# Tree attention: causal mask added by 32x32 tiles, and the first weighting of a query chunk placed behind both halves of a step's scores

## What was changed

The mask is held as four blocks of 128 query columns by 32 key rows, on 64 partitions. It is added by matmuls of 32 rows by 32 columns: those of a share's first bank use the first 32 rows of the array, those of the second bank the next 32, and the two heads of a pair follow each other for each block of keys. Steps with one share do this in two pairs of heads, one head to a bank. The count of matmuls is the same. Second, the weighting that opens a chunk (`w` is the step that is weighed) is issued behind the last share of the scores of the step at hand, and not behind the first.

```diff
--- before.py
+++ after.py
@@ -93,7 +93,7 @@
         core.identity = sb("identity", [P, P])
         core.identity16 = sb("identity16", [P, P], F16)
         core.ones = sb("ones", [P, P])
-        core.causal = sb("causal", [P, P], F16)
+        core.causal = sb("causal", [P, NT, P], F16)
         core.minus_half = sb("minus_half", [P, NT])
         core.eps = sb("eps", [P, NT])
         core.idle = sb("idle", [P, 2])
@@ -176,14 +176,17 @@
             pool.affine_select(out=core.identity[:], in_=core.identity[:], compare_op=ALU.not_equal, fill=1.0,
                                base=0, pattern=[[-1, P]], channel_multiplier=1).then_inc(made, 1)
 
-            pool.affine_select(out=core.causal[:], in_=core.causal[:], compare_op=ALU.is_ge, fill=CAUSAL,
-                               base=0, pattern=[[-1, P]], channel_multiplier=1).then_inc(made, 1)
+            for r in range(2):
+                rows = core.causal[32 * r:32 * r + 32]
+                pool.wait_ge(made, 8 + r)
+                pool.affine_select(out=rows, in_=rows, compare_op=ALU.is_ge, fill=CAUSAL, base=0,
+                                   pattern=[[-32, NT], [1, P]], channel_multiplier=-1).then_inc(made, 1)
 
         @block.vector
         def _(dve):
-            dve.wait_ge(made, 9)
+            dve.wait_ge(made, 10)
             nc.vector.tensor_copy(core.identity16[:], core.identity[:]).then_inc(made, 1)
-            dve.wait_ge(made, 10)
+            dve.wait_ge(made, 11)
 
 
 def after(eng, sem, count):
@@ -684,17 +687,23 @@
                     pe.wait_ge(loaded[qc], (j + 1) * (16 * LOADS))
                 pe.wait_ge(exped.sem, exped.part(j, shares_before(n) + u + 1 - HALVES))
                 to = places(n, u)
-                for h in heads_of(n, u):
-                    bank, at = columns(n, h)
-                    diagonal = kt >= NT * qc
-                    for k in range(0, P, 32):
-                        keys = (kt % NT) * P + k
-                        last = nc.tensor.matmul(to[k:k + 32, bank, at:at + CH - q0], keyT[:, kt // NT, h, keys:keys + 32],
-                                                queryT[:, qc, h, q0:CH], start=True, stop=not diagonal)
-                    if diagonal:
+                diagonal = kt >= NT * qc
+                heads = [h for h in heads_of(n, u)]
+                for pair in (heads[0::2], heads[1::2]) if shares(n) == 1 else (heads,):
+                    for h in pair:
+                        bank, at = columns(n, h)
                         for k in range(0, P, 32):
-                            last = nc.tensor.matmul(to[k:k + 32, bank, at:at + P], core.causal[:, k:k + 32],
-                                                    core.identity16[:], start=False, stop=True)
+                            keys = (kt % NT) * P + k
+                            last = nc.tensor.matmul(to[k:k + 32, bank, at:at + CH - q0],
+                                                    keyT[:, kt // NT, h, keys:keys + 32], queryT[:, qc, h, q0:CH],
+                                                    start=True, stop=not diagonal)
+                    for k in range(NT if diagonal else 0):
+                        for h in pair:
+                            bank, at = columns(n, h)
+                            rows = slice(32 * bank, 32 * bank + 32)
+                            last = nc.tensor.matmul(to[32 * k:32 * k + 32, bank, at:at + P],
+                                                    core.identity16[rows, 32 * bank:32 * bank + 32],
+                                                    core.causal[rows, k, :], start=False, stop=True)
                 last.then_inc(scored.sem, 1)
 
             def weigh(j, n):
@@ -723,14 +732,16 @@
 
             def at(j, n, more):
                 w = n - LAG
+                opens = w >= 0 and w % len(STEPS) in [0] + [last_of(qc) + 1 for qc in range(QC - 1)]
                 for u in range(shares(n % len(STEPS))):
                     if n < len(STEPS):
                         scores(j, n, u)
                     elif more:
                         scores(j + 1, n - len(STEPS), u)
-                    if u == 0 and 0 <= w < len(STEPS):
+                    here = u == (shares(n % len(STEPS)) - 1 if opens else 0)
+                    if here and 0 <= w < len(STEPS):
                         weigh(j, w)
-                    elif u == 0 and w >= len(STEPS) and more:
+                    elif here and w >= len(STEPS) and more:
                         weigh(j + 1, w - len(STEPS))
                 for g in range(len(SPANS)):
                     if n == start_of(g + 1) - 1 + DEN_LAG:
```

## The computation

```python
paths = jax.nn.sigmoid(x @ Wp + bp).reshape(Bc, Tc, H, Dt).transpose(0, 2, 1, 3)
pq = paths[:, :, :, None, :]
pk = paths[:, :, None, :, :]
agree = pq * pk + (1.0 - pq) * (1.0 - pk)
sim = jnp.cumprod(agree, axis=-1).sum(axis=-1) / Dt
causal_mask = jnp.triu(jnp.ones((Tc, Tc), dtype=bool), k=1)
sim = jnp.where(causal_mask[None, None], -jnp.inf, sim)
attn = jax.nn.softmax(sim, axis=-1)
ctx = jnp.einsum('bhqk,bhkd->bhqd', attn, V)
```

## The kernel as it stood

| | |
|---|---|
| time, median of 3 runs | 1646.01 us (1645.82 to 1647.03) |
| the profiled execution: its own time / its span | 1643.03 / 1641.2 us |
| mean granted TensorE clock | 0.981 |
| TensorE matmul busy | 1540.2 us (94%), x15800 |
| VectorE busy | 1331.1 us (81%) |
| ScalarE busy | 970.5 us (59%) |
| scores, line 692 | 335.5 us busy, x5120 |
| mask, line 696 | 103.9 us busy, x2048 |
| weighting, line 708 | 296.8 us busy, x2560 |
| exponentials, line 762 | 524.5 us busy, x576 |

### One profiled run, no edit

The page is one execution under the profiler, slowest core; times in us unless marked ns, Lnnn a source line. Parts: engine busy times, 40 slices in busy tenths (PEclk is TensorE's granted clock), DMA queues, the critical chain, the costliest instruction groups (busy, mean ns, idle before and its releaser), DMA issues. The chain is left out here.

```text
span 1641.2 us, 37996 instructions
## 1 busy us (share of the span) xinstructions
PE 1540.2 (94%) x15800; PEld 819.2 (50%) x15800; DVE 1331.1 (81%) x1488; ACT 970.5 (59%) x1140; POOL 261.6 (16%) x277
## 2 busy tenths in 40 slices
PE   8999799999999999996999999989999699999997
PEld 6777344445444444442555555545555244444443
DVE  2566599999999999996587887777877699999995
ACT  2222699999999999991443553445534354444452
POOL 0000000000000000000232132222232034444444
PEclk9999899999999999998999999999999899999999
DMA  6999924425163552501646366375410344444442
GB/s 203 243 240 228 229 55 106 101 65 122 41 141 73 146 111 56 137 24 57 165 134 175 102 170 174 84 157 156 125 40 1 114 105 116 115 115 115 113 108 74
DMA packets 319806, 198.50 MB, mean 121 GB/s; under 512 B 160011, under 2 KB 283275, under 8 KB 319653
## 3 DMA queue, kind: packets, MB, share of 16 engines
q1 hardware_dynamic: 319653, 196.28, 47.0%
HBM read 118.11 MB, written 42.47 MB: 98 GB/s over the span
## 5 line engine op out<-in xcount | busy, mean ns | idle before, releaser
L762 ACT ACTIVATE probs<-psum 128x1024 f32<-128x1024 f32 (+1 forms) x576 | 524.5, 1001 | 51.8 <-PE psum L696 24.1
L804 DVE TENSOR_TENSOR sums<-sums,probs 128x2048 f32<-128x2048 f32 (+2 forms) x224 | 414.5, 1850 | 20.8 <-ACT probs L762 0.9
L692 PE MATMUL psum<-queryT,keyT 128*32 128x512 f16 (+3 forms) x5120 | 335.5, 349 | 10.3 <-ACTq L42 9.8
L708 PE MATMUL psum<-probs,value 128*32 128x512 f32 (+3 forms) x2560 | 296.8, 530 | 15.4 <-ACT numer L767 13.7
L692 PEld LDWEIGHTS psum<-queryT,keyT 128*32 128x32 f16 x5120 | 156.0, 97 | 208.7 <-issue 123.2
L1518 PE MATMUL psum<-ternaryT,xqT 128*128 128x512 bf16 x1024 | 227.7, 381 | 15.4 <-DMA xqT<-xq 12.6
L1549 ACT ACTIVATE hid<-psum,undo 128x512 f32<-128x512 f32 x128 | 87.4, 684 | 156.6 <-PE psum L1518 156.6
L1518 PEld LDWEIGHTS psum<-ternaryT,xqT 128*128 128x128 bf16 x1024 | 100.3, 98 | 138.5 <-DMA xqT<-xq 13.4
L1260 POOL TENSOR_TENSOR rstd<-moments,eps 128x4 f32<-128x4 f32 x16 | 3.2, 198 | 880.8 <-DVE moments L1334 880.8
L332 PE MATMUL psum<-w_vz,xT 128*128 128x296 f32 x512 | 134.9, 418 | 0.0
L1179 PE MATMUL psum<-resT,xw_q 128*128 128x512 f32 x256 | 117.0, 612 | 12.7 <-ACT qT L1238 12.0
(11 more groups left out here) (110 smaller groups left out, 1898.7 us busy)
## 6 DMA issues: line engine op xcount, KB each, us to landing
keyT<-feat_d SPq DMA_DIRECT2D x128, 128.0 KB, 3.0
queryT<-feat_d SPq DMA_DIRECT2D x64, 256.0 KB, 4.6
v_d<-vs SPq DMA_DIRECT2D x32, 256.0 KB, 5.0
feat_d<-featT SPq DMA_DIRECT2D x8, 1024.0 KB, 4.5
value<-v_d SPq DMA_DIRECT2D x32, 256.0 KB, 5.7
ctxT_d<-numer SPq DMA_DIRECT2D x32, 256.0 KB
tree_ctxT<-ctxT_d SPq DMA_DIRECT2D x8, 1024.0 KB, 6.0
tree_inverse<-inverse_d SPq DMA_DIRECT2D x32, 256.0 KB, 8.2
```

What stands on the lines that cost most here:

```text
L692: last = nc.tensor.matmul(to[k:k + 32, bank, at:at + CH - q0], keyT[:, kt // NT, h, keys:keys + 32], queryT[:, qc, h, q0:CH], start=True, ...
L708: last = nc.tensor.matmul(psum[32 * h:32 * h + 32, NUM, q0:CH], value[:, kt // NT, kt % NT, 32 * h:32 * h + 32], probs[n % RING][:, h, q0:CH],
L762: nc.scalar.activation(into, heads, ACT.Exp, scale=1.0 / DEPTH).then_inc(exped.sem, 1)
L804: nc.vector.tensor_tensor(into[:, :, q0:CH], other[:, :, q0:CH], tile[:, :, q0:CH], ALU.add)\
```

## On the chip

The edit cost 1.5% of the run time.

The changed kernel takes 1669.91 us in the median of 4 runs (1662.62 to 1675.68), against 1645.91 us (1642.67 to 1647.03) for the kernel before: a ratio of 1.0147, with a 95% interval of 1.0101 to 1.0192. It is about 24 us slower. The profiled execution after took 1662.62 us with a span of 1660.8 us; it was the fastest of the four. Its span is 19.6 us longer than the one before (1641.2 us), less than the loss of the medians.

What follows compares the result with a forecast made beforehand. The prediction took three engines as nearly full in the tree attention, with VectorE capping the gain. The reordering's 3 to 4 us and the mask's 1 us came to 4.5 us off 1646.0, giving 1641.5 us, range 1635 to 1656.

Steps and rivals of the forecast that it cites:

- the later weighting: Tree attention, where a chunk opens: TensorE's score work moves into its 12.8 us wait for the numerators' copy; 3 to 4 us won.
- the mask's sum: Tree attention's diagonal steps: up to 15 us saved by heads running together, against 512 tile-shape changes; put at 1 us won.
- what a change between 128-row and 32-row tiles costs TensorE: Tree attention's mask: 512 changes, 64 an item over 8 items, at 0.03 us each, would eat the 15 us.
- the saving from heads that run side by side: Tree attention's mask: 512 quads take about 31 us; two heads in different array rows run together, saving up to 15 us.
- the strongest way to slower: Mask matmuls: the array empties at each shape change, up to 0.2 us, 100 us of TensorE, about half hidden; some 1680 us.
- VectorE caps the gain near 8 us: Tree attention: VectorE waits for ScalarE only 8.4 us, so mending every late score wins about 8 us before its adds set the pace.

## Looking back

### Why the prediction was wrong

I forecast 1641.5 us, a small gain from both halves of the change: 1 us from the mask and 3 to 4 us from the later weighting. The kernel took 1669.91 us, 24 us more than before. The step that failed is one term of the mask's sum: what a change between 128-row and 32-row tiles costs TensorE, 0.03 us in the forecast and 0.12 us measured.

**The main cause.** Each change of tile shape, in either direction, keeps the next matmul back by about 0.12 us, and there are 512 of them. With the mask's tiles 128 rows deep and every matmul in the same place, eight scores and eight masks of 128 columns take 0.22 us; with 32-row tiles they take 0.40 us. Of the 0.18 us lost per group, 0.12 us lie ahead of the mask and 0.12 us behind it (0.18 us to the next start, less the 0.06 us that eight small matmuls cost: with each small group issued twice the stretch took 0.24 us), and 0.055 us were won because the heads of two banks run side by side. There are 32 groups an item and 8 items: 256 x 0.18 = 46 us more of TensorE. Putting the 128-row tiles back took the kernel from 1.0147 to 0.9967 times the time before, and the stage from 584.7 to 554.8 us, so that 30 of the 46 us had reached the end. The rest seems to have been taken up where TensorE would have waited for ScalarE to free score banks: its weight loads waited 88.2 us for that with 128-row tiles and 62.4 us with the small ones. That this is where the other 16 us went is read from those two sums and was not tested by itself.

What the 0.12 us consist of is open. In the trace of the changed kernel the weight loads behind a change of shape start with their matmuls (564.80 and 564.81 us), while with 128-row tiles throughout they start 0.05 us ahead (561.78 and 561.83 us). So at a change the loads are no longer brought forward. How much of the 0.12 us is that, and how much the array running empty, no run separates.

**The term as I put it.** At 0.03 us a change the 512 changes cost 15 us, just enough to eat the saving from heads that run side by side. The saving was right: 256 x 0.055 = 14 us, against 15. The change costs 0.12 us, four times as much, 61 us in all. Nothing in the rows given with the forecast supported 0.03 us; it was a wish for balance.

**It could have been read beforehand.** The kernel before changes tile shape in its cross attention. These are the last matmul of one line and the first of the next, once without a change of shape (128 rows to 128 rows, all columns in use) and once with one (to 32 rows):

```profile
1004.84 0.59 PE L1145 MATMUL psum<-xw_o,tree_ctxT 128*128 128x512 f32 x1
1005.27 0.27 PE L1189 MATMUL psum<-identity,soft 128*77 128x128 f32 x1
```

```profile
1010.02 0.59 PE L1145 MATMUL psum<-xw_o,cT 128*128 128x512 f32 x1
1010.54 0.35 PE L1185 MATMUL psum<-xkeyT,qT 32*128 32x77 f32 x4
```

The same matmul of 0.59 us is followed after 0.43 us where the shape stays and after 0.52 us where it changes: 0.09 us, in the trace of the kernel before. Two more borders with a change, from 1000.20 to 1000.72 and from 909.97 to 910.49 us, also take 0.52 us, and another without one, from 871.84 to 872.27 us, takes 0.43 us. At 0.09 us, 512 changes are 46 us against 14 saved, and the forecast would have been slower. Judged by overlap such a border looks like no stop at all: the next matmul starts before the modelled end of the last one (1010.61). But that is so at the border without a change too (1005.27 before 1005.43); only the start-to-start time, beside that of a border without a change, shows the cost. The Trainium skill, "TensorEngine Tiling (Array Packing)", section "Key Properties", says that changing the tiling mode, and not merely the tile, drains the TensorE. The traces agree in that the next matmul comes 0.09 to 0.12 us later at each change; they do not show the array emptying as such.

**What the forecast named as the strongest way to slower** was this very mechanism: the array runs empty at each change, up to 0.2 us, some 100 us of TensorE against 15 saved, about half of it hidden in waits for free score banks, 1680 us. With the mask alone changed, the kernel took 1678.58 us, 1.0210 times the time before. That the two numbers are so near is luck, as two misses cancel: a change cost 0.12 us instead of 0.2, and less was hidden. With the mask alone the stage grew by 33.7 of the 46 us, and the waits for free score banks fell only from 55.6 to 40.7 us. The mechanism was right, and it should have been the likeliest case.

**The later weighting** of a chunk's opening was forecast right in its mechanism: TensorE no longer stands still for the copy of the numerators (12.8 us before, no such wait after), and ScalarE gets its scores sooner. I put 3 to 4 us on it; alone it gained 7.6 us in the medians, 9 us by the ratio (0.9945, 0.9926 to 0.9963), and 6.7 us of stage. The error was to let only about a quarter of the 12.8 us arrive. ScalarE waited 6.6 us less for scores, VectorE 5.5 us less for ScalarE, and ScalarE waited 6.7 us for VectorE in place of 1.4. That fits the forecast that VectorE caps the gain near 8 us, but no run changed VectorE's work, so the cap is not shown.

So the change is a loss of about 35 us in the mask (1.0210) and a gain of about 10 us in the later weighting beside it (594.5 to 584.7 us of stage), together 24 us slower. The later weighting had no part in the loss (it is faster alone), and the mask's place behind both heads' scores a few us at most: with 128-row tiles in that place the kernel took 1637.73 us, against 1635.49 us with the mask in its old place.

### What to carry to other kernels

Before small tiles are put between large ones, count the changes of shape and price each from a border in the trace: the start-to-start time of the last matmul before a change, less that of the same matmul where the shape stays. A short matmul group (here 0.11 us) can't earn back two changes of 0.12 us, even if it runs twice as dense. And never judge a stop of TensorE by busy time or by overlap, as both grow from modelled ends: here the mask's busy time fell from 96.0 to 59.5 us while the stage became 24 us longer, and most of the fall (to 69.7 us) came already when the same 128-row matmuls were put eight in a row.

### What the runs showed of the hardware

- A change from 128x32 to 32x32 tiles, and back, costs about 0.12 us each way, whether 8 or 16 small matmuls stand between. The weight loads behind a change start with their matmuls instead of 0.05 us ahead.
- 32x32 matmuls in different rows of the array, each row group writing its own bank, do run together: eight more of 128 columns took 0.06 us, as long as four of the 128x32 shape.
- A cost on an engine that counted as nearly full, but waited for free banks, passed through to two thirds or more (29.9 and 33.7 of 46 us of stage) and nearly whole on top of that (13.2 of 14 us), each from one pair of profiled executions.
- From run to run the time of one kernel moved against its mean granted clock: the changed kernel took 1662.62 us at 0.983, 1667.08 at 0.978, 1672.74 at 0.975 and 1675.68 at 0.974; the kernel before, in the later runs, took 1638.68 us at 0.982 and 1648.60 at 0.976. In the tree attention the profiled executions show 1.00 up to 740 us. What set the clock in the rest is not shown.
